# Edge stage of a graph network layer: where TensorE turns a group's exponents

**Profiler page.** How to read it: one execution, slowest core, us unless ns; L and a number is a source line. 1 busy time by engine, 2 the same in 40 slices (tenths; PEclk the granted TensorE clock), 3 DMA queues, 4 the chain that set the end, 5 groups by cost and what they waited for, 6 DMA issues and landing times. The chain is left out here.

```text
span 3026.6 us, 62501 instructions
## 1 busy us (share of the span) xinstructions
PE 2532.6 (84%) x18451; PEld 1862.3 (62%) x18451; DVE 2241.2 (74%) x4077; ACT 1278.9 (42%) x2915; POOL 1431.7 (47%) x1337
## 2 busy tenths in 40 slices
PE   0795999999999999999565498958999999988368
PEld 0353666666666666666355255547999999987246
DVE  8544888888888888888646377667887887846941
ACT  0341556555655555555412011136555555433111
POOL 4687777777777777777352135044000000015023
PEclk9997999999999999999875699979899999998779
DMA  6226999999999999999322423210000000012131
GB/s 162 68 82 188 276 273 268 269 277 269 276 269 275 270 273 270 269 273 272 95 61 80 129 95 94 75 53 15 17 12 12 11 12 12 12 38 52 48 105 37
DMA packets 245626, 426.92 MB, mean 141 GB/s; under 512 B 54403, under 2 KB 156092, under 8 KB 245345
## 3 DMA queue, kind: packets, MB, share of 16 engines
q0 software_dynamic: 87056, 235.55, 27.7%
q1 hardware_dynamic: 126846, 157.73, 18.0%
q10 hardware_dynamic: 31568, 31.62, 3.1%
HBM read 508.03 MB, written 150.71 MB: 218 GB/s over the span
## 5 line engine op out<-in xcount | busy, mean ns | idle before, releaser
L1105 POOL DMA_INDIRECT edge_kv<-scratch_kv,edge_idx x784 | 892.8, 1139 | 278.5 <-issue 196.2
L1460 PE MATMUL edge_ps_o<-edge_vals,edge_onehot 128*128 128x264 f32 x1568 | 439.5, 403 | 12.2 <-ACT edge_rows L1319 4.0
L2953 PE MATMUL msg_ps_o<-all_fp,msg_at 125*123 125x256 bf16 x3375 | 428.8, 275 | 5.5 <-issue 3.5
L1319 ACT ACTIVATE edge_rows<-edge_ps_o 128x264 f32<-128x264 f32 x784 | 294.9, 391 | 265.9 <-PE edge_ps_o L1460 251.2
L2953 PEld LDWEIGHTS msg_ps_o<-all_fp,msg_at 125*123 125x123 bf16 x3375 | 366.8, 136 | 9.3 <-issue 4.0
L1130 DVE TENSOR_TENSOR edge_prod<-edge_ps_q,edge_kv 128x512 f32<-128x512 f32 x392 | 257.3, 686 | 147.2 <-PE edge_ps_q L1375 135.3
L1460 PEld LDWEIGHTS edge_ps_o<-edge_vals,edge_onehot 128*128 128x128 f32 x1568 | 259.1, 189 | 174.2 <-ACT edge_rows L1319 122.2
L1239 ACT ACTIVATE edge_hid<-edge_ps_h,edge_b 128x512 f32<-128x512 f32 x392 | 247.4, 682 | 167.8 <-PE edge_ps_h L1344 165.4
L1375 PE MATMUL edge_ps_q<-edge_qw,edge_slots 128*128 128x256 bf16 x2352 | 295.0, 276 | 9.5 <-DMA edge_qw<-scratch_qc 9.3
L1375 PEld LDWEIGHTS edge_ps_q<-edge_qw,edge_slots 128*128 128x128 bf16 x2352 | 217.0, 99 | 118.9 <-issue 83.9
L1204 DVE TENSOR_TENSOR edge_vals<-edge_kv,edge_exg 128x1024 f32<-128x1024 f32 x196 | 260.4, 1329 | 1.8 <-ACT edge_exg L1256 1.8
(11 more groups left out here) (602 smaller groups left out, 4368.2 us busy)
## 6 DMA issues: line engine op xcount, KB each, us to landing
edge_qw<-scratch_qc SPq DMA_DIRECT2D x980, 192.0 KB
scratch_part<-edge_rows ACTq DMA_DIRECT2D x196, 396.0 KB
scratch_part<-edge_rows ACTq DMA_DIRECT2D x196, 132.0 KB
edge_ef<-in_edge_t_dram SPq DMA_DIRECT2D x98, 256.0 KB, 4.4
edge_sgb<-scratch_seg SPq DMA_DIRECT2D x98, 256.0 KB, 4.9
ffn_ffn_w<-in_L_ffn_w_dram SPq DMA_DIRECT2D x16, 1024.0 KB, 8.3
edge_kv<-scratch_kv,edge_idx POOLq DMA_INDIRECT x784
scratch_kv<-tab_kvrow SPq DMA_DIRECT2D x25, 250.0 KB
```

The source lines that it names most:

```text
L1105: pool.indirect_dma_start(kv[p][:, t, :], None, K.kv_d, bass.IndirectOffsetOnAxis(ap=idx[p][:, t:t + 1], axis=0)).then_inc(rows_in[p][q], 16)
L1319: act.activation(rows[q % 2][:, t, :], ps_o[t % 2][:, 0:RW], ACT.Copy).then_inc(row_ready, 1)
L1460: pe.matmul(ps_o[t % 2][:, 0:RW], onehot[q % 2][:, t, :], vals[q % 2][:, t, :], start=True, stop=True).then_inc(out_done, 1)
L2953: m = pe.matmul(ps_o[gl % 3][0:GR, 0:D], at[gl % 3][:, h, :], K.fp[:, h, k, :], start=h == 0 and k == 0, stop=h == NT - 1 and k == 2)
```

**Old kernel.**

| What | Value |
|---|---|
| device time, median of 3 runs | 3033.15 us (3027.44 to 3035.23) |
| profiled execution, its own time | 3028.44 us |
| its span, from first to last instruction | 3026.6 us |
| TensorE matmul, busy | 2532.6 us (84%), 18451 instructions |
| TensorE weight loads, busy | 1862.3 us (62%) |
| VectorE, busy | 2241.2 us (74%), 4077 instructions |
| ScalarE, busy | 1278.9 us (42%) |
| GpSimd, busy | 1431.7 us (47%) |
| sums L1460 | 1568 matmuls, 439.5 us |
| vals L1204 | 196 instructions, 260.4 us |

**Computes.**

```python
Q, K, V = (h @ Wq), (h @ Wk), (h @ Wv)        # each (n, H, HD)
score = einsum('ehd,ehd->eh', Q[dst], K[src]) / sqrt(HD)
score = score + relu(efeat @ W1 + b1) @ W2 + b2
m = segment_max(score, dst)
ex = exp(score - m[dst])
denom = segment_sum(ex, dst)
out = segment_sum((ex / denom[dst])[:, :, None] * V[src], dst)
```

**Patch.** TensorE's transpose of a group's exponents moves from the end of the turn before to the group's own first quarter, behind its first two `hidden` products and ahead of `queries`. The prologue keeps the transpose of group 0. The last group has no `hidden` products of a next one, so its transpose still follows the last sum of the group before. Nothing else is edited, and no other engine's program differs.

```diff
--- before.py
+++ after.py
@@ -1441,6 +1441,8 @@
                         if more and q < 2:
                             hidden(G + 1, q, 0)
                             hidden(G + 1, q, 1)
+                        if q == 0 and (not isinstance(G, int) or G > 0):
+                            turn_exponents(G)
                         if there(X, NX):
                             queries(X, (q + 1) % NQ, G + 1 if q < NQ - 1 else G + 2)
                         if q == 0:
@@ -1464,9 +1466,7 @@
                                 mix_attend(it)
                             else:
                                 mix_out(it)
-                    if more:
-                        turn_exponents(G + 1)
-                    else:
+                    if not more:
                         mix_out(it)
 
             group_turns(pe, turn)
```

**After the run.** The edit saved 0.58% of the run time.

| | before | changed |
|---|---|---|
| median, us (7 runs each) | 3027.44 (3025.14 to 3035.23) | 3010.44 (3009.15 to 3020.03) |
| span of the profiled execution, us | 3026.6 | 3007.3 |
| ratio, 95% interval | | 0.9942 (0.9929 to 0.9954) |

The changed kernel is faster by 0.58%, 17 to 18 us. The predicted 3005 us came from a saving of 28.7 us, counted from a median of 3033.15 us of three runs; with four more runs of the kernel before its median is 3027.44. The saving is to be compared, not the time: 28.7 predicted, about 18 measured. The time itself lies within the range of 2997 to 3018, but only 5 us from the 3005 because the median before came out 5.7 lower than the one that the sum started from; that part of the agreement is luck.

A forecast was written before the change was run, and what follows sets the result against it. TensorE sets the pace, with VectorE close behind. 24 odd boundaries x 0.41 plus 23 even x 0.82 give 28.7 us, from 3033.15 to 3004.5, said as 3005 us; range 2997 to 3018.

The forecast's parts named there:

- forecast A: First sums of each group: VectorE's vals become the last thing TensorE waits for; 28.7 us saved, 3005 us; chance 0.66.
- B, TensorE gets all it saves: Group boundaries: TensorE keeps its whole saving, 42.4 us, 2991 us, needing VectorE's run 0.3 us shorter; chance 0.05.
- C, the jump stays visible: Even boundaries: 0.32 us of loop jump and register work stays unhidden; 21.3 us saved, 3012 us; chance 0.16.
- D, the bias addition: VectorE's vals lengthened 0.93 us beside GpSimd's bias addition, inside the dense run; 6 us left, 3027 us; chance 0.06.
- E: ScalarE's first ReLUs: the late transpose holds them up beyond their idle time; 25 us slower, 3058 us; chance 0.04.
- F: No change, 3033 us: exponents come later and the transpose waits as long, or DMA holds up gathers; chance 0.03.
- An engine here starts about 0.05 after its releaser ends: First sums behind VectorE's vals: a 0.05 us release, subtracted from the room in each kind of group.
- 0.05 to 0.2 of release: Unknown release delay at the first sums, allowed for in the range together with the scatter of runs.
- 0.82: Saving in us that VectorE allows per even group: 0.87 less 0.05; 23 groups give 18.9 us.
- 0.41: Saving in us that VectorE allows per odd group: 0.46 less 0.05; 24 groups give 9.8 us.

The follow-up runs named there:

- The dose on VectorE: Unused 128x384 comparison on VectorE behind quarter 3's sums: in the changed kernel 3033.43 us (1.0012), in the kernel before 3032.86 us (1.0016).
- the move of its sums: VectorE's sums of quarter 3 put behind the vals of the next quarter 0: in the changed kernel 2982.95 us, in the kernel before 3029.23 us.
- its relief: Changed kernel with ScalarE's two stores of quarter 0 issued behind the first two ReLUs instead of ahead: 3011.15 us (0.9947 against the kernel before).
- a dose of 0.20 us: Unused 128x128 subtraction on VectorE behind less_max: ratio 0.9942 in the changed kernel, 0.9991 in the kernel before, both against the kernel before.

**Why the prediction was right, and what was mis-sized.**

**The place and the mechanism hold.** The wait at the transpose is gone but for 2 of 49, the reordering freed the boundary, and VectorE's vals took over at the first sums of every group (forecast A). The dose on VectorE shows it one for one, and the move of its sums takes the wait away.

**Its own sign of being wrong came up.** The prediction said that a stage that does not get shorter by 20 to 32 us makes the forecast wrong. By the period the stage got shorter by 17.8. The predicted time holds within its range, the predicted saving does not. Two more signs came out otherwise: two groups take 48.1 us (2 x 24.04) where 47.6 was forecast and 48.84 was before, and VectorE's idle ahead of the products of quarter 2 did not shrink (1.23 at 817.26 as at 825.00 before). What shrank is its idle in quarter 1, in the odd group from 0.91 to 0.73, the 0.18 by which that kind of group came sooner.

**B, TensorE gets all it saves:** wrong. It was 42.4 us, and VectorE's run did not get shorter: from the queries at 816.39 to the end of the vals at 827.80 it takes 11.41 us, and before it took 835.54 - 824.13 = 11.41 too, with these queries:

```profile
824.13 1.49 PE L1375 MATMUL edge_ps_q<-edge_qw,edge_slots 128*128 128x256 bf16 x12
```

Once VectorE's order allows it, the saving against the kernel before is 47 us (3029.70 - 2982.95), or (24.42 - 23.52) x 47 = 42 by the period.

**C, the jump stays visible:** wrong, though its 47.9 for two groups is nearer to the 48.1 than the forecast's 47.6. The hidden products of the even boundary start at 824.06, 0.08 before the modelled end of the sums (821.79 + 2.35), without idle. That the total fell near C's 3012 is chance.

**D, the bias addition:** wrong. The vals of 2.15 us are still those of quarter 1 (806.97), ahead of idle time; those of quarters 0 took 1.22.

**E and F:** wrong. ScalarE's lateness fits within its slack, and its relief changed nothing. The transpose came a little cheaper than reckoned: it takes 800.74 - 800.58 = 0.16 of the queue, not 0.26, which nobody waited for.

**Two terms of the sum were mis-sized.** The first is "An engine here starts about 0.05 after its releaser ends". It was taken from the transpose behind ScalarE; the sums behind VectorE start 0.19 to 0.20 behind it, some 0.145 more than reckoned, in 47 groups: 6.8 us. The range did hold "0.05 to 0.2 of release", but the sum took the low end, from the row of another instruction. What counts is not the pair of engines: L1390 and L1405 start 0.20 and 0.05 behind the same exg.

The second was put at nothing, without a reason: behind a wait the first sums of a group run slower. They hold the queue for 804.62 - 803.54 = 1.08 us against 837.40 - 836.41 = 0.99 before, 0.09 to 0.10 with what follows up to the scores (3.56 against 839.87 - 836.41 = 3.46). With 0.095 in 47 groups that is 4.5 us. Together 28.7 - 6.8 - 4.5 = 17.4, against 17.8 by the period. It fits each kind of group as well: 0.82 less 0.24 is the 0.58 of the even ones, 0.41 less 0.24 nearly the 0.18 of the odd ones. The round closes with VectorE's run: its 11.41 us are unchanged, the release is shorter, and from an odd group's first sums to the queries that start the next run it takes 816.39 - 803.54 = 12.85 us in place of 824.13 - 811.37 = 12.76.

What stays open is why a start takes 0.05, 0.10, 0.15 or 0.20 us. The runs show that the pair of engines and the load of the weights don't decide it, and that the place of the wait and the written-out form each change it; what the sequencer does in between is not shown. Why the sums behind a wait hold the queue longer is open too.

**What to carry to other kernels.**

When a stall on one engine is removed, look for a run without idle time on the second engine that spans the stall: here it capped the gain. If so, move that engine's own deferrable work behind what the first one waits for, in the same change. Here the two reorderings were worth 18 and 0 us alone, and 47 together. A new wait is not free even if it is short: it is paid with the delay of its release and a slower restart, here 0.15 us beyond the 0.05 that was reckoned, and 0.09.

**What was not expected of the hardware.**

- Two 64-row matmuls side by side took 1.06 us and one alone 1.05. With a transpose over the whole array between them the two took 1.05 us each.
- In the loop the first sums started 0.20 us behind VectorE's end with the wait ahead of other waits, and 0.15 with it last; in the groups written out it was 0.10 and 0.15. Behind ScalarE the transpose and L1405 started at 0.05 and L1390 at 0.20 in the loop and 0.10 outside. Behind such a wait four matmul records of sums held the queue for 1.05 to 1.08 us, behind other work for 0.99.
- Idle time that a wait for VectorE caused was put down to "issue" where further waits stood between that wait and the matmul, and to VectorE where none did.
- A run of instructions without marked idle held gaps of some 0.1 to 0.2 us, which took most of a dose of 0.20 us.
